# Attention with mixture of experts on one core: the row of maxima by a transfer within SBUF, and a new order on four engines

## Chip, cores and metric

One core of a Trainium2 chip runs the whole program. The metric is the device time of one execution in microseconds (us); lower is better.

## What is computed

x has 4 x 512 rows of 512 values. First cross attention over 4 x 8 = 32 heads of 64 rows each, with the context as key and as value, is added to x. Then a layer of 8 experts (2 for each row) and a shared expert is added. The change touches only the first part:

```python
s = SCALE * jnp.log(k_length.astype(jnp.float32))[:, None, None, None]
attn = jnp.einsum('bhdq,bhdk->bhqk', qh, kh)
attn = jax.nn.softmax(s * attn, axis=-1)
out = jnp.einsum('bhqk,bhdk->bhdq', attn, vh)
...
x = x + _L0_xcond_ref(_layernorm(x, axis=-1), ctx_2048, ctx_2048, itok_B_779_1933)
```

## The kernel before

Two blocks run one after the other: `attention_block`, then `experts_block`. In the first a head is (i, p): i is a pair of heads (a tile of 128 rows), p is 0 or 1; h = 2i + p counts heads. Each engine has a program of its own, written out by hand: a prologue, then `step(i, p)` for every head, the first eight steps and the last four unrolled and the rest in a loop. Semaphores alone bind the engines; each engine takes its instructions strictly in its order.

A score is made of a high and a low part. k_hl holds keys' high part in its upper 64 partitions and the low part below; q_hi holds the query's high part twice. q_lo holds the query's low part in partitions 0 to 63, and in partition 64 a row with the negated maximum of each query, which k_h1, with a row of ones there, adds to all scores, so that the exponent never overflows. Without the maxima nothing of the head's low scores can be computed.

What the engines do for a head in a step:
- GpSimd, `queries(i, p)`: from the statistics (mv, made by VectorE) in three short instructions (L303, L305, L308) rstd; then k_hl's low part (L319), q_f (L323), q_lo (L327). `pair(i)` is its order: queries(i + 1, 1), add_attention(i - 1) (L336, adds attn to x1), queries(i + 2, 0), tile_sigma(i - 1) (L303 to L308 again).
- ScalarE, `step`: numerators of head h - 1 (L409), exponents of h + 1 (L400, two halves), `highs` of h + 3: k_hl (L382), q_hi (L385), k_h1 (L387); `max_row` of h + 2 (L391); for p = 0 tile_norm, for p = 1 tile_copy.
- TensorE, `step`: scores_high of h + 1 (L659), max_scores of h + 2, first half (L639), scores_low of h + 1 (L667), weigh_values of h, chunk 0 (L683), max_scores second half, chunks 1 to 3, then `spread_row` of h + 2 (L647): four small matmuls that turn the four columns of maxima into one row of PSUM.
- VectorE, `step`: turn_sums of h - 1 (L533), take_max of h + 2, first half (L524), head_stats of h + 3 (L505, L510), take_max second half; for p = 0 normalize(i - 1) (L538, L541, L547, the attn product); for p = 1 tile_stats(i - 1) (L553, L556, of x1 after the addition), tile_turn(i - 3) (L50) and values(i + 1) (L518).
- SyncE issues all transfers.

A step makes maxima in two halves, since ps_max holds two chunks: max_scores of the second half waits until take_max has read the first.

Of the kernel before, what the change touches and what calls it, by code (L numbers as in the profile page):

```python
# [25 lines left out]
ALU = mybir.AluOpType  # L26
ACT = mybir.ActivationFunctionType
AX = mybir.AxisListType
F32 = mybir.dt.float32
# [63 lines left out]
def attention_block(nc, ctx, dims, dram, keep):  # L93
# [39 lines left out]
    gate_sb = sb("gate_sb", [E, L])  # L133
    neg_ident = sb("neg_ident", [P, P], F32R)
    zeros_f = sb("zeros_f", [P, L])
# [41 lines left out]
    max_taken = sem("max_taken")  # L177
    row_ready = sem("row_ready")
    row_made = sem("row_made")
    v_made = sem("v_made")  # L180
# [195 lines left out]
    def _(act):  # L376
        def highs(i, p):

            act.wait_ge(k_landed[p], 32 * (i + 1))
            if not isinstance(i, int) or i >= 1:  # L380
                act.wait_ge(s_ready, 2 * (2 * i + p - 1))
            nc.scalar.activation(k_hl[p][:, :], kd[p][:, :], ACT.Copy).then_inc(khi_made, 1)  # L382
            act.wait_ge(rstd_made, 2 * i + p + 1)
            act.wait_ge(x_landed[p], 32 * (i + 1))
            nc.scalar.activation(q_hi[p][:, :], xd[p][:, :], ACT.Identity, scale=rstd[p][:, 0:1],  # L385
                                 bias=rstd[p][:, 1:2]).then_inc(qhi_made, 1)
            nc.scalar.activation(k_h1[p][0:DH, :], kd[p][0:DH, :], ACT.Copy).then_inc(kh1_made, 1)  # L387

        def max_row(i, p):
            act.wait_ge(row_ready, 2 * i + p + 1)  # L390
            nc.scalar.activation(q_lo[p][DH:DH + 1, :], ps_max[0:1, 0, :], ACT.Copy).then_inc(row_made, 1)  # L391

# [31 lines left out]
        def step(i, p, b):  # L424

            if within(i, p, -1):
                numerators(*((i - 1, 1) if p == 0 else (i, 0)))
            if within(i, p, 1):
                exponents(*((i, 1) if p == 0 else (i + 1, 0)))
            if within(i, p, 3):  # L430
                highs(*((i + 1, 1) if p == 0 else (i + 2, 0)))
            if within(i, p, 2):
                max_row(i + 1, p)
            if p == 0 and within(i, p, -4):
                tile_norm(i - 2, b)
            if p and within(i, p, -7):
                tile_copy(i - 3)
# [4 lines left out]

        act.wait_ge(consts_made, 1)
        highs(0, 0)
        act.wait_ge(len_cast, 1)
        nc.scalar.activation(len_ln[:, :], len_f[:, :], ACT.Ln).then_inc(len_logged, 1)
        highs(0, 1)
        act.wait_ge(gate_turned, 1)
        nc.scalar.activation(gate_t[:, :, :], ps_o[1][:, 0:KC * E].rearrange("p (c e) -> p c e", c=KC),
# [3 lines left out]
        exponents(0, 0)  # L453
        highs(1, 0)
        max_row(0, 1)
        for i in range(4):
# [29 lines left out]
    def _(dve):  # L486
# [10 lines left out]
        for p in range(2):  # L497
            nc.vector.tensor_scalar(k_h1[p][DH:DH + 1, :], zeros_f[DH:DH + 1, :], 1.0, None,
                                    ALU.add).then_inc(consts_made, 1)
        dve.wait_ge(ident_made, 1)  # L500
        nc.vector.tensor_scalar(neg_ident[:, :], ident[:, :], -1.0, None, ALU.mult).then_inc(consts_made, 1)

# [19 lines left out]
        def take_max(i, p, half):  # L522
            dve.wait_ge(max_ready, 2 * (2 * i + p) + half + 1)
            nc.vector.tensor_reduce(qmax[p][:, 2 * half:2 * half + 2], ps_max[:, :, :], AX.X,  # L524
                                    ALU.max).then_inc(max_taken, 1)
# [57 lines left out]
        def step(i, p, b, turns):  # L583

            if within(i, p, -1):
                turn_sums(*((i - 1, 1) if p == 0 else (i, 0)))
            if within(i, p, 2):
                take_max(i + 1, p, 0)
            if within(i, p, 3):
                head_stats(*((i + 1, 1) if p == 0 else (i + 2, 0)))  # L590
            if within(i, p, 2):
                take_max(i + 1, p, 1)
            if p == 0 and within(i, p, -1):
                normalize(i - 1)
            if p and within(i, p, -2):
                tile_stats(i - 1)
            if p and within(i, p, -7):
                tile_turn(i - 3, 1 - b)
            if p and within(i, p, 1):
                values(i + 1, 1 - b, turns + b)  # L600

# [27 lines left out]
    def _(pe):  # L629
        def max_scores(i, p, half):  # L630

            pe.wait_ge(klo_made, 2 * i + p + 1)
            pe.wait_ge(qhi_made, 2 * i + p + 1)
            if half or p or not isinstance(i, int) or i >= 1:
                pe.wait_ge(max_taken, 2 * (2 * i + p) + half)
            if half == 0 and (p or not isinstance(i, int) or i >= 1):
                pe.wait_ge(row_made, 2 * i + p)
            for j in range(2):
                last = nc.tensor.matmul(ps_max[:, j, :], q_hi[p][:, bass.ts(2 * half + j, P)], k_hl[p][:, :],  # L639
                                        start=True, stop=True)  # L640
            last.then_inc(max_ready, 1)

        def spread_row(i, p):

            pe.wait_ge(max_taken, 2 * (2 * i + p) + 2)
            for c in range(KC):
                last = nc.tensor.matmul(ps_max[0:1, 0, bass.ts(c, P)], qmax[p][:, c:c + 1], neg_ident[:, :], start=True,  # L647
                                        stop=True)
            last.then_inc(row_ready, 1)

# [3 lines left out]
        def scores_high(i, p):  # L654

            if p or not isinstance(i, int) or i >= 1:
                pe.wait_ge(exp_done, 2 * (2 * i + p))
            for c in range(KC):
                nc.tensor.matmul(ps_s[:, c, :], chunk_keys(k_hl[p], c, P), q_hi[p][:, :], start=True, stop=False)  # L659

        def scores_low(i, p):

            pe.wait_ge(row_made, 2 * i + p + 1)
            pe.wait_ge(kh1_made, 2 * i + p + 1)
# [23 lines left out]
        def step(i, p, b, turns):  # L688

            following = (i, 1) if p == 0 else (i + 1, 0)  # L690
            if within(i, p, 1):
                scores_high(*following)
            if within(i, p, 2):
                max_scores(i + 1, p, 0)
            if within(i, p, 1):
                scores_low(*following)
            weigh_values(i, p, b, [0])
            if within(i, p, 2):
                max_scores(i + 1, p, 1)
            weigh_values(i, p, b, [1, 2, 3])  # L700
            if within(i, p, 2):
                spread_row(i + 1, p)

        pe.wait_ge(ident_made, 1)
        pe.wait_ge(consts_made, 7)
        max_scores(0, 0, 0)
# [5 lines left out]
        max_scores(0, 0, 1)  # L712
        spread_row(0, 0)
        scores_high(0, 0)
        max_scores(0, 1, 0)
        scores_low(0, 0)
        max_scores(0, 1, 1)
        spread_row(0, 1)
        for i in range(4):
# [9 lines left out]

        pe.wait_ge(row_made, NH)  # L730
        for q in range(dims["early_logits"]):
# [810 lines left out]
```

## Time and profile before

| | us |
|---|---|
| median of 3 runs (lowest, highest) | 692.52 (691.81, 692.8) |
| the profiled execution | 692.92 |
| its span, first to last instruction | 690.9 |

| engine | busy us over the span | share |
|---|---|---|
| TensorE (matmul) | 643.7 | 93% |
| TensorE (weight load) | 521.9 | 76% |
| VectorE | 573.7 | 83% |
| ScalarE | 395.8 | 57% |
| GpSimd | 346.7 | 50% |

The profile is one execution. Busy time says how long an engine worked, not whether the end of the program waited for it. Attention ends at 263.7 us of the span, and the experts take the rest.

### The profile page before, as it was taken

Reading aid. Unit: us, or ns where it says so; the run is one execution under the profiler, and the core shown is the slowest. Engines: PE = TensorE matmul, PEld = TensorE weight load, DVE = VectorE, ACT = ScalarE, POOL = GpSimd, SP = SyncE. Lnnn points to the kernel's source line nnn. Section 1 sums busy time; section 2 is a strip of 40 time slices with the busy share of each in tenths; the row PEclk is TensorE's granted clock in tenths of the full one; section 3 lists DMA queues with packets and bytes.
Section 4 is the critical chain, followed back from the end, with each engine's and each line's share of the span. In section 5 each row is a group of like instructions: output and inputs, shape, how many; then the busy total and the mean of one; then the engine's idle time right before and its main releaser. Section 6 shows DMA issues by size and latency. Waiting matters only on the chain.

```text
span 690.9 us, 13079 instructions
## 1 busy us (share of the span) xinstructions
PE 643.7 (93%) x3644; PEld 521.9 (76%) x3644; DVE 573.7 (83%) x933; ACT 395.8 (57%) x568; POOL 346.7 (50%) x434
## 2 busy tenths in 40 slices
PE   3799999999999997999999999999999999999890
PEld 2466656666566624999999999999999999999880
DVE  5378899999999885887889989989899899895773
ACT  4577788878788773112265565565665665654100
POOL 5367878877787640064223534633435424212544
PEclk9999999999999999999999999999999999999995
DMA  6463444343443610302979999999999999963767
GB/s 205 130 199 108 130 129 131 115 141 116 145 129 117 221 64 28 127 1 65 253 226 308 290 305 285 288 305 294 285 298 297 297 294 288 296 207 104 248 210 273
DMA packets 90846, 137.34 MB, mean 199 GB/s; under 512 B 11096, under 2 KB 51032, under 8 KB 90816
## 3 DMA queue, kind: packets, MB, share of 16 engines
q1 hardware_dynamic: 83456, 112.84, 53.1%
q0 software_dynamic: 7360, 24.12, 10.5%
q8 instruction: 15, 0.25, 0.2%
q14 instruction: 15, 0.12, 0.1%
HBM read 99.70 MB, written 20.97 MB: 175 GB/s over the span
## 4 chain that ended last, share of the span: by engine, by line
PE 54%; DVE 4%; DMA 1%; issue 1%; POOL 0%; ACT 0%; POOLq 0%; DVEq 0%; ACTq 0%
PE ps_h L1404 12%; PE ps_h L1405 12%; PE ps_h L1406 12%; PE ps_y L1421 6%; PE ps_y L1422 6%; PE ps_y L1423 6%; DMA xt<-ys 1%; DVE x L1324 1%; PE ps_y L1431 1%; DVE x_lo L1147 1%; DVE g_f L1160 0%; DVE g_hi L1165 0%; DVE top_i L1198 0%; DVE xt L50 0%; DVE g_lo L1167 0%
## 5 line engine op out<-in xcount | busy, mean ns | idle before, releaser
L1404 PE MATMUL ps_h<-x_hi,w_hi 128*128 128x256 f32 x744 | 210.6, 283 | 2.0 <-DVE x_lo L1147 2.0
L1405 PE MATMUL ps_h<-x_lo,w_hi 128*128 128x256 f32 x744 | 210.1, 282 | 0.0
L1406 PE MATMUL ps_h<-x_hi,w_lo 128*128 128x256 f32 x744 | 209.2, 281 | 0.0
L1404 PEld LDWEIGHTS ps_h<-x_hi,w_hi 128*128 128x128 f32 x744 | 134.4, 181 | 3.8 <-DVE x_lo L1147 2.2
L1405 PEld LDWEIGHTS ps_h<-x_lo,w_hi 128*128 128x128 f32 x744 | 134.2, 180 | 1.2
L1406 PEld LDWEIGHTS ps_h<-x_hi,w_lo 128*128 128x128 f32 x744 | 134.9, 181 | 0.0
L683 PE MATMUL ps_o<-probs,v_t 128*128 128x512 f32 x256 | 120.1, 593 | 0.0
L1013 POOL DMA_INDIRECT ys<-y_sb,slots_out x46 | 50.5, 1099 | 88.2 <-ACT y_sb L1089 74.2
L524 DVE TENSOR_REDUCE qmax<-ps_max 128x2 fp32r<-128x1024 f32 x64 | 78.3, 1224 | 17.1 <-PE ps_max L639 14.8
L86 DVE TENSOR_TENSOR w_lo<-w_f,w_hi 128x1408 fp32r<-128x1408 f32 x50 | 79.0, 1617 | 1.1 <-ACT w_hi L75 0.3
L1078 ACT ACTIVATE silu<-ps_h 128x256 f32<-128x256 f32 (+1 forms) x93 | 33.7, 371 | 78.7 <-PE ps_h L1406 77.7
L683 PEld LDWEIGHTS ps_o<-probs,v_t 128*128 128x128 f32 x256 | 48.8, 190 | 36.1 <-issue 32.1
L400 ACT ACTIVATE probs<-ps_s,s_pair 128x1024 f32<-128x1024 f32 x64 | 67.8, 1110 | 12.2 <-PE ps_s L667 8.2
L1421 PE MATMUL ps_y<-w_hi,g_hi 128*128 128x512 f32 x186 | 74.1, 398 | 0.4 <-DVE g_lo L1167 0.3
L1422 PE MATMUL ps_y<-w_lo,g_hi 128*128 128x512 f32 x186 | 73.1, 393 | 0.0
L1423 PE MATMUL ps_y<-w_hi,g_lo 128*128 128x512 f32 x186 | 72.5, 390 | 0.0
L75 ACT ACTIVATE w_hi<-w_f 128x1408 fp32r<-128x1408 f32 x50 | 68.4, 1378 | 5.5 <-DMA w_f<-in_L_ffn_w_dram 4.8
L639 PE MATMUL ps_max<-k_hl,q_hi 128*128 128x512 f32 x128 | 52.0, 488 | 18.8 <-POOL k_hl L319 9.0
L1072 ACT ACTIVATE x_hi<-xt 128x512 fp32r<-128x512 f32 x62 | 38.2, 630 | 54.1 <-DVE xt L50 53.8
L1089 ACT ACTIVATE y_sb<-ps_y,slots_out 128x512 f32<-128x512 f32 x46 | 31.7, 689 | 64.2 <-PE ps_y L1423 59.6
L1003 POOL DMA_INDIRECT x_rows<-xn,slots_in x46 | 49.4, 1075 | 26.5 <-POOL slots_in L999 19.5
L639 PEld LDWEIGHTS ps_max<-k_hl,q_hi 128*128 128x128 f32 x128 | 22.6, 198 | 42.4 <-issue 29.9
(148 smaller groups left out, 1182.3 us busy)
## 6 DMA issues: line engine op xcount, KB each, us to landing
w_f<-in_L_ffn_w_dram SPq DMA_DIRECT2D x46, 704.0 KB, 4.3
w_f<-in_L_ffn_w_dram SPq DMA_DIRECT2D x23, 512.0 KB, 4.8
xt<-x_rows SPq DMA_DIRECT2D x184, 64.0 KB
xd<-in_x_dram SPq DMA_DIRECT2D x64, 128.0 KB, 2.6
kd<-in_ctx_dram SPq DMA_DIRECT2D x64, 128.0 KB, 2.6
xt<-ys SPq DMA_DIRECT2D x12, 512.0 KB, 5.7
w_f<-in_L_ffn_w_dram SPq DMA_DIRECT2D x23, 192.0 KB, 5.9
k_rows<-in_ctx_dram SPq DMA_DIRECT2D x64, 64.0 KB, 2.0
```

What stands on the lines that cost most here:

```text
L75: nc.scalar.activation(hi[:, :, :], f[:, :, :], ACT.Copy).then_inc(made, 1)
L86: nc.vector.tensor_tensor(lo[:, :, :], f[:, :, :], hi[:, :, :].bitcast(F32), ALU.subtract).then_inc(made, 1)
L400: nc.scalar.activation(probs[p][:, c, :], ps_s[:, c, :], ACT.Exp, scale=s_pair[:, bass.ts(i, 1)]).then_inc(exp_done, 1)
L524: nc.vector.tensor_reduce(qmax[p][:, 2 * half:2 * half + 2], ps_max[:, :, :], AX.X, ALU.max).then_inc(max_taken, 1)
L639: last = nc.tensor.matmul(ps_max[:, j, :], q_hi[p][:, bass.ts(2 * half + j, P)], k_hl[p][:, :], start=True, stop=True)
L683: last = nc.tensor.matmul(ps_o[p][:, :], v_t[b][:, c, p:p + 2, :], probs[p][:, c, :], start=c == 0, stop=c == KC - 1)
L1404: nc.tensor.matmul(acc, hi[:, c, cols], x_hi[b][:, c, :], start=c == 0, stop=False)
L1405: nc.tensor.matmul(acc, hi[:, c, cols], x_lo[b][:, c, :], start=False, stop=False)
L1406: last = nc.tensor.matmul(acc, lo[:, c, cols], x_hi[b][:, c, :], start=False, stop=c == KC - 1)
L1421: nc.tensor.matmul(ps_y[j][:, :], g_hi[0:r, m, tokens], hi[0:r, m, :], start=m == 0, stop=False)
L1422: nc.tensor.matmul(ps_y[j][:, :], g_hi[0:r, m, tokens], lo[0:r, m, :], start=False, stop=False)
L1423: last = nc.tensor.matmul(ps_y[j][:, :], g_lo[0:r, m, tokens], hi[0:r, m, :], start=False, stop=m == MH - 1)
```

## The change

- The row of maxima no longer goes over TensorE, PSUM and ScalarE. ScalarE's `max_row` issues a transfer from qmax (128 partitions, 4 values each) to the row in partition 64 of q_lo, when both halves of the maxima are taken. `spread_row` and `neg_ident` are gone. The row holds the maxima with their sign, and k_h1's row is -1 instead of 1.
- The row's element 4q + c comes from partition q, column c, so max_scores takes its queries strided (`chunk_keys`), as scores_high takes keys.
- take_max of the first half waits for the transfer of two heads earlier, which reads the same qmax.
- VectorE's step: normalize (p = 0) and values (p = 1) come right behind turn_sums; tile_stats comes ahead of the second take_max.
- TensorE's step: chunk 0 of the values, maxima, chunk 1, low scores, chunk 2, maxima, chunk 3. scores_high waits for the first exponent at chunk 0 and for the second at chunk 2.
- ScalarE: k_h1 is made after the transfer's issue.

```diff
-    row_ready = sem("row_ready")
-    row_made = sem("row_made")
+    row_landed = [sem(f"row_landed{p}") for p in range(2)]
...
-        def highs(i, p):
+        def key_high(i, p):
 
             act.wait_ge(k_landed[p], 32 * (i + 1))
             if not isinstance(i, int) or i >= 1:
                 act.wait_ge(s_ready, 2 * (2 * i + p - 1))
             nc.scalar.activation(k_hl[p][:, :], kd[p][:, :], ACT.Copy).then_inc(khi_made, 1)
+
+        def query_high(i, p):
+
             act.wait_ge(rstd_made, 2 * i + p + 1)
             act.wait_ge(x_landed[p], 32 * (i + 1))
             nc.scalar.activation(q_hi[p][:, :], xd[p][:, :], ACT.Identity, scale=rstd[p][:, 0:1],
                                  bias=rstd[p][:, 1:2]).then_inc(qhi_made, 1)
+
+        def added_key(i, p):
+
             nc.scalar.activation(k_h1[p][0:DH, :], kd[p][0:DH, :], ACT.Copy).then_inc(kh1_made, 1)
 
         def max_row(i, p):
-            act.wait_ge(row_ready, 2 * i + p + 1)
-            nc.scalar.activation(q_lo[p][DH:DH + 1, :], ps_max[0:1, 0, :], ACT.Copy).then_inc(row_made, 1)
+            act.wait_ge(max_taken, 2 * (2 * i + p) + 2)
+            act.sem_inc(act_passed, 1)
+            act.dma_start(q_lo[p][DH:DH + 1, :].bitcast(F32), qmax[p][:, :].bitcast(F32)).then_inc(row_landed[p], 16)
+
+        def highs(i, p):
+
+            key_high(i, p)
+            query_high(i, p)
 
         def exponents(i, p):
             if not isinstance(i, int) or i >= 1:
@@ -431,6 +441,8 @@
                 highs(*((i + 1, 1) if p == 0 else (i + 2, 0)))
             if within(i, p, 2):
                 max_row(i + 1, p)
+            if within(i, p, 3):
+                added_key(*((i + 1, 1) if p == 0 else (i + 2, 0)))
             if p == 0 and within(i, p, -4):
...
         highs(0, 0)
+        added_key(0, 0)
...
         for p in range(2):
-            nc.vector.tensor_scalar(k_h1[p][DH:DH + 1, :], zeros_f[DH:DH + 1, :], 1.0, None,
+            nc.vector.tensor_scalar(k_h1[p][DH:DH + 1, :], zeros_f[DH:DH + 1, :], -1.0, None,
                                     ALU.add).then_inc(consts_made, 1)
-        dve.wait_ge(ident_made, 1)
-        nc.vector.tensor_scalar(neg_ident[:, :], ident[:, :], -1.0, None, ALU.mult).then_inc(consts_made, 1)
...
         def take_max(i, p, half):
             dve.wait_ge(max_ready, 2 * (2 * i + p) + half + 1)
+            if half == 0 and (not isinstance(i, int) or i >= 1):
+                dve.wait_ge(row_landed[p], 16 * i)
             nc.vector.tensor_reduce(qmax[p][:, 2 * half:2 * half + 2], ps_max[:, :, :], AX.X,
                                     ALU.max).then_inc(max_taken, 1)
 
@@ -584,20 +599,20 @@
 
             if within(i, p, -1):
                 turn_sums(*((i - 1, 1) if p == 0 else (i, 0)))
+            if p == 0 and within(i, p, -1):
+                normalize(i - 1)
+            if p and within(i, p, 1):
+                values(i + 1, 1 - b, turns + b)
             if within(i, p, 2):
                 take_max(i + 1, p, 0)
             if within(i, p, 3):
                 head_stats(*((i + 1, 1) if p == 0 else (i + 2, 0)))
+            if p and within(i, p, -2):
+                tile_stats(i - 1)
             if within(i, p, 2):
                 take_max(i + 1, p, 1)
-            if p == 0 and within(i, p, -1):
-                normalize(i - 1)
-            if p and within(i, p, -2):
-                tile_stats(i - 1)
             if p and within(i, p, -7):
                 tile_turn(i - 3, 1 - b)
-            if p and within(i, p, 1):
-                values(i + 1, 1 - b, turns + b)
...
-            if half == 0 and (p or not isinstance(i, int) or i >= 1):
-                pe.wait_ge(row_made, 2 * i + p)
             for j in range(2):
-                last = nc.tensor.matmul(ps_max[:, j, :], q_hi[p][:, bass.ts(2 * half + j, P)], k_hl[p][:, :],
+                last = nc.tensor.matmul(ps_max[:, j, :], chunk_keys(q_hi[p], 2 * half + j, P), k_hl[p][:, :],
                                         start=True, stop=True)
             last.then_inc(max_ready, 1)
 
-        def spread_row(i, p):
-
-            pe.wait_ge(max_taken, 2 * (2 * i + p) + 2)
-            for c in range(KC):
-                last = nc.tensor.matmul(ps_max[0:1, 0, bass.ts(c, P)], qmax[p][:, c:c + 1], neg_ident[:, :], start=True,
-                                        stop=True)
-            last.then_inc(row_ready, 1)
-
         def chunk_keys(k, c, rows):
             return k[0:rows, c:L:KC]
 
         def scores_high(i, p):
 
-            if p or not isinstance(i, int) or i >= 1:
-                pe.wait_ge(exp_done, 2 * (2 * i + p))
             for c in range(KC):
+                if c % 2 == 0 and (p or not isinstance(i, int) or i >= 1):
+                    pe.wait_ge(exp_done, 2 * (2 * i + p) - 1 + c // 2)
                 nc.tensor.matmul(ps_s[:, c, :], chunk_keys(k_hl[p], c, P), q_hi[p][:, :], start=True, stop=False)
 
         def scores_low(i, p):
 
-            pe.wait_ge(row_made, 2 * i + p + 1)
+            pe.wait_ge(row_landed[p], 16 * (i + 1))
             pe.wait_ge(kh1_made, 2 * i + p + 1)
...
             following = (i, 1) if p == 0 else (i + 1, 0)
             if within(i, p, 1):
                 scores_high(*following)
+            weigh_values(i, p, b, [0])
             if within(i, p, 2):
                 max_scores(i + 1, p, 0)
+            weigh_values(i, p, b, [1])
             if within(i, p, 1):
                 scores_low(*following)
-            weigh_values(i, p, b, [0])
+            weigh_values(i, p, b, [2])
             if within(i, p, 2):
                 max_scores(i + 1, p, 1)
-            weigh_values(i, p, b, [1, 2, 3])
-            if within(i, p, 2):
-                spread_row(i + 1, p)
+            weigh_values(i, p, b, [3])
...
-        spread_row(0, 0)
         scores_high(0, 0)
         max_scores(0, 1, 0)
         scores_low(0, 0)
         max_scores(0, 1, 1)
-        spread_row(0, 1)
```

How VectorE's instructions moved, for step (2, 1), the part of step (3, 0) up to its head_stats, and the semaphores that they wait for. x1 is the sum that GpSimd's addition makes. Before:

```order
L553 BN_STATS stats2<-x1 128x6 [waits rstd2_made,x1_made]
L556 BN_AGGR mv2<-stats2 128x2 [waits stats2_raw]
L518 STREAM_TRANSPOSE v_t1<-k_rows1 128x2x4x32 [waits pv_done,k_rows_landed1]
L533 STREAM_TRANSPOSE sums_t<-ps_o1 64x512 [waits recip_made,pv_done]
L524 TENSOR_REDUCE qmax0<-ps_max 128x2 [waits max_ready]
L505 BN_STATS stats1<-xd1 128x6 [waits x_landed1]
```

and with the change:

```order
L568 BN_STATS stats2<-x1 128x6 [waits rstd2_made,x1_made]
L571 BN_AGGR mv2<-stats2 128x2 [waits stats2_raw]
L539 TENSOR_REDUCE qmax1<-ps_max 128x2 [waits max_ready]
L548 STREAM_TRANSPOSE sums_t<-ps_o1 64x512 [waits recip_made,pv_done]
L553 RECIPROCAL recip_col<-sums_t 128x16 [waits sums_turned]
L556 STREAM_TRANSPOSE recip<-recip_col 128x512 [waits recip_made]
L562 TENSOR_TENSOR attn<-numer,recip 128x512 [waits x1_made,numer_made,recip_made]
L539 TENSOR_REDUCE qmax0<-ps_max 128x2 [waits row_landed0,max_ready]
L518 BN_STATS stats1<-xd1 128x6 [waits x_landed1]
```

Between the statistics of x1 and those of the next head now stand a reduction and the three instructions of normalize; values stand ahead of this piece. From i = 3 on tile_turn (L50) stands in both.

ScalarE, step (3, 1) from the second exponent on, before:

```order
L400 ACTIVATE probs0<-ps_s,s_pair 128x1024 [waits s_ready]
L382 ACTIVATE k_hl0<-kd0 128x512 [waits s_ready,k_landed0]
L385 ACTIVATE q_hi0<-xd0,rstd0 128x512 [waits x_landed0,rstd_made]
L387 ACTIVATE k_h10<-kd0 64x512
L391 ACTIVATE q_lo1<-ps_max 1x512 [waits row_ready]
```

and with the change:

```order
L410 ACTIVATE probs0<-ps_s,s_pair 128x1024 [waits s_ready]
L380 ACTIVATE k_hl0<-kd0 128x512 [waits s_ready,k_landed0]
L386 ACTIVATE q_hi0<-xd0,rstd0 128x512 [waits x_landed0,rstd_made]
L396 DMA q_lo1<-qmax1 1x128x4 [waits max_taken]
L391 ACTIVATE k_h10<-kd0 64x512
```

The row is now issued as a transfer behind q_hi, and k_h1 follows it.

## Rows read from the trace of the kernel before

**Rows 1.** Busy time by stretch: us, then each engine (instructions), clock, DMA share, GB/s.
```profile
57.00:232.00 175.00, 169.72 (x590) 108.13 (x590) 161.06 (x221) 141.63 (x194) 138.88 (x199) 1.00 0.42 127
```

**Rows 2.** Who waited for whom, 57 to 232 us: total, times, longest.
```profile
PE ps_max L639 <- ACT q_lo L391: 4.5, 12, 0.4
...
POOL var_e L303 <- DVE mv L510: 0.2, 1, 0.2
```

**Rows 3.** The instructions of line 336, 57 to 232 us.
```profile
L336 POOL TENSOR_TENSOR x<-x,attn x12: 1273/1278/1282, 65.5 to 222.2; 128x512 f32 x12
```

**Rows 4.** GpSimd in order of time: start, us, engine, line, operation.
```profile
116.86 0.22 POOL L303 TENSOR_SCALAR var_e<-mv 128x1 f32<-128x1 f32 x1 [0.22 <-DVE mv L510]
...
119.78 0.97 POOL L323 TENSOR_SCALAR q_f<-xd,rstd 64x512 f32<-64x512 f32 x1 [0.22 <-POOL k_hl L319]
...
122.47 1.28 POOL L336 TENSOR_TENSOR x<-x,attn 128x512 f32 x1 [0.29 <-issue]
...
125.56 1.30 POOL L319 TENSOR_TENSOR k_hl<-kd,k_hl 64x512 fp32r<-64x512 f32 x1
127.07 0.76 POOL L323 TENSOR_SCALAR q_f<-xd,rstd 64x512 f32<-64x512 f32 x1 [0.22 <-POOL k_hl L319]
```

**Rows 5.** VectorE in order of time, 123 to 135 us.
```profile
123.04 0.18 DVE L510 BATCH_NORM_AGGREGATE mv<-stats 128x2 f32<-128x6 f32 x1 [0.16 <-DVE stats L505]
123.33 1.23 DVE L524 TENSOR_REDUCE qmax<-ps_max 128x2 fp32r<-128x1024 f32 x1
124.47 0.68 DVE L553 BATCH_NORM_STATS2 stats<-x 128x6 f32 x1
...
125.51 1.17 DVE L50 STREAM_TRANSPOSE x_turned<-x_blocks 128x512 f32<-128x512 f32 x1
126.55 1.13 DVE L518 STREAM_TRANSPOSE v_t<-k_rows 128x256 f32<-128x256 f32 x2
...
131.74 0.24 DVE L538 RECIPROCAL recip_col<-sums_t 128x16 f32<-128x16 f32 x1
...
132.76 1.58 DVE L547 TENSOR_TENSOR attn<-numer,recip 128x512 f32<-128x512 f32 x1
134.37 0.72 DVE L533 STREAM_TRANSPOSE sums_t<-ps_o 64x512 f32<-64x512 f32 x1
```

**Rows 6.** VectorE and GpSimd near the end of attention.
```profile
243.31 0.69 DVE L547 TENSOR_TENSOR attn<-numer,recip 128x512 f32<-128x512 f32 x1
...
244.09 2.58 POOL L336 TENSOR_TENSOR x<-x,attn 128x512 f32<-128x512 f32 x1 [3.14 <-DVE attn L547]
...
246.71 0.69 DVE L553 BATCH_NORM_STATS2 stats<-x 128x6 f32<-128x512 f32 x1 [0.42 <-POOL x L336]
```

**Rows 7.** TensorE in order of time, at the start of attention.
```profile
25.95 0.59 PE L647 MATMUL ps_max<-neg_ident,qmax 128*1 128x128 f32 x4 [1.32 <-DVE qmax L524]
...
28.15 1.05 PE L639 MATMUL ps_max<-k_hl,q_hi 128*128 128x512 f32 x2
```

**Rows 8.** GpSimd and TensorE in the last pairs.
```profile
236.27 1.28 POOL L336 TENSOR_TENSOR x<-x,attn 128x512 f32<-128x512 f32 x1 [0.17 <-issue]
...
240.98 1.10 PE L667 MATMUL ps_s<-q_lo,k_h 96*128 96x512 f32 x4
```

**Rows 9.** Transfers by what they move, attention: issuing queue, count, KB, us to landing.
```profile
k_rows<-in_ctx_dram SPq DMA_DIRECT2D x64, 64.0 KB, 2.0
...
len_i<-in_itok_B_dram SPq DMA_DIRECT2D x1, 2.0 KB, 2.6
```

**Rows 10.** ScalarE and TensorE in order of time, 118 to 124 us.
```profile
118.23 0.81 ACT L385 ACTIVATE q_hi<-xd,rstd 128x512 fp32r<-128x512 f32 x1 [0.89 <-POOL rstd L308]
...
120.86 1.10 PE L667 MATMUL ps_s<-q_lo,k_h 96*128 96x512 f32 x4
...
121.70 2.12 ACT L400 ACTIVATE probs<-ps_s,s_pair 128x1024 f32<-128x1024 f32 x2 [0.20 <-PE ps_s L667]
123.70 0.63 ACT L382 ACTIVATE k_hl<-kd 128x512 fp32r<-128x512 f32 x1
```

More of the change, by code:

```diff
@@ L133, in attention_block @@
     gate_sb = sb("gate_sb", [E, L])
-    neg_ident = sb("neg_ident", [P, P], F32R)
     zeros_f = sb("zeros_f", [P, L])
@@ L447, in _ @@
         highs(0, 1)
+        added_key(0, 1)
         act.wait_ge(gate_turned, 1)
@@ L454, in _ @@
         highs(1, 0)
+        added_key(1, 0)
         max_row(0, 1)
@@ L692, in step @@
                 scores_high(*following)
+            weigh_values(i, p, b, [0])
             if within(i, p, 2):
                 max_scores(i + 1, p, 0)
+            weigh_values(i, p, b, [1])
             if within(i, p, 1):
                 scores_low(*following)
-            weigh_values(i, p, b, [0])
+            weigh_values(i, p, b, [2])
             if within(i, p, 2):
                 max_scores(i + 1, p, 1)
-            weigh_values(i, p, b, [1, 2, 3])
-            if within(i, p, 2):
-                spread_row(i + 1, p)
+            weigh_values(i, p, b, [3])
         pe.wait_ge(ident_made, 1)
-        pe.wait_ge(consts_made, 7)
+        pe.wait_ge(consts_made, 6)
         max_scores(0, 0, 0)
@@ L728, in _ @@
             step(i, 1, i % 2, i // 2)
-        pe.wait_ge(row_made, NH)
+        pe.wait_ge(max_taken, 2 * NH)
         for q in range(dims["early_logits"]):
```

## The prediction

> **What bounds the kernel now.** I read the times by stretch first, then who waits for whom, then two engines in order of time over one pair of heads. The change touches only the attention stage, the first 263.7 us of the profiled execution. TensorE is busy 169.72 of the 175 us of its steady stretch, VectorE 161.06, GpSimd only 138.88 [rows 1]. By busy share GpSimd is the last engine one would suspect. The waits say otherwise: in those 175 us GpSimd waited for another engine once, for 0.2 us [rows 2]; the rest of its idle time lies between its own instructions. An engine that never waits for others sets the pace. Its additions to x1 (L336), one for each pair, start from 65.5 to 222.2 us, 12 of them [rows 3]: 156.7/11 = 14.245 us for a pair. That is GpSimd's own program, gaps included. TensorE's wait of 4.5 us for ScalarE's row (L391), 12 times [rows 2], lies in the shadow of it.
>
> VectorE is nearly full too (92%), with only short gaps. The reader should see what it has to deliver to GpSimd and what it gets from it: head_stats (mv) starts a queries call, and the addition (L336) feeds tile_stats (L553).
>
> **The change, part by part.**
>
> *spread_row and ScalarE's copy go.* Four small matmuls and one activation a head. They are off the path in the steady stretch, since GpSimd does not wait for them: 0. The transfer that takes their place starts once both take_max are done and q_hi is made.
>
> *normalize earlier, and values earlier.* By themselves moves within VectorE's program: no instruction is added. What matters is what stands between tile_stats and the next head_stats for p = 0.
>
> *tile_stats ahead of the second take_max.* This closes a loop of one pair. VectorE's statistics of head (i+1, 1) start GpSimd's queries call; in its program the addition for tile i-1 follows; that releases tile_stats(i-1) on VectorE; and behind it VectorE now has the second take_max, tile_turn, turn_sums, normalize and the first take_max before it reaches the statistics that start GpSimd's next turn. Sum it.
>
> GpSimd's part: from var_e at 116.86 to the end of the addition at 122.47 + 1.28 = 123.75, which is 6.89 us. In it q_f (L323) took 0.97 where it takes 0.76 when no attn product is running beside it [rows 4]; in the new order attn comes later in GpSimd's turn, so 6.68.
>
> VectorE's part, from start to start [rows 5]: tile_stats 1.04 (124.47 to 125.51), take_max 1.14 (123.33 to 124.47), tile_turn 1.04 (125.51 to 126.55), turn_sums 0.72 + 0.03, reciprocal and transposition 1.02 (131.74 to 132.76), the first take_max 1.14, head_stats 1.02 (0.68, a gap of 0.16, 0.18). That is 7.15 without attn. The attn product takes 1.58 + 0.03 beside a long GpSimd instruction [rows 5], 0.69 when GpSimd is idle [rows 6]. In the new turn it comes some 5.2 us behind the end of the addition, where GpSimd has the last 0.3 us of q_lo and then short instructions: I take 0.95, nearer to the row with an idle GpSimd.
>
> The two crossings: 0.2 us from mv to var_e [rows 4]; from the addition to VectorE 0.04 (244.09 + 2.58 = 246.67, then 246.71) [rows 6], or 0.2 as in the other direction.
>
> Low 6.68 + 7.15 + 0.72 + 0.24 = 14.79; high 6.89 + 7.15 + 1.61 + 0.40 = 16.05; taken 6.68 + 7.15 + 0.95 + 0.24 = **15.02 us a pair, 0.78 over 14.245**. Before, the same loop had no second take_max, and no normalize, in it, but values (1.13): 6.89 + 7.15 - 1.14 - 1.02 + 1.13 + 0.40 = 13.4 us, under GpSimd's own turn; so it did not show. Twelve additions lie in the steady stretch, and the first pair after the start is partly held: 12.5 x 0.78 = **+9.7 us**.
>
> *Start.* At head 2 the maxima's matmuls start at 28.15, behind the spread at 25.95 and four score matmuls (2.20 us later) [rows 7]. Now these four run before the second maximum is taken. A chunk of values stands ahead instead (0.8 us). I count 0.9 us there and something less for the next head: **-1.5 us** (0 to -2.5).
>
> *Tail.* In the last pairs the addition ends at 236.27 + 1.28 = 237.55 and the last low score matmuls start at 240.98 [rows 8], 3.4 us later. Now between them stand tile_stats 1.04, take_max 1.22, and the transfer, 2.6: 4.9 with the crossings. **+1.6 us** (0 to 2.5).
>
> *The transfer.* Transfers that SyncE issues land after 2.0 us for 64 KB and 2.6 us for 2 KB [rows 9]. I take 2.0 to 2.6 for this one of 2 KB, issue included; the trace has none that ScalarE issues. Whether it delays anything: count from the end of mv of (i+1, 1). GpSimd's rstd is done 1.5 us later (0.2, and the time from var_e at 116.86 to the start of q_hi at 118.23 less a crossing), ScalarE's q_hi, 0.81, at about 2.4 [rows 4, 10]. Then comes the transfer L, then the low scores, of which the first exponent starts 0.84 behind their beginning, 2.12 for both exponents, 0.63 for the next k_hl copy and two crossings: 6.4 + L. GpSimd wants that copy for its k_hl (L319), which starts 1.81 us behind the end of the addition (125.56 - 123.75): at 0.2 + 6.68 + 1.81 = 8.7. So a transfer of up to 2.3 us is hidden. At 2.6 it is not quite. By the Trainium skill, "DMA: Bandwidth & Descriptors", section Anatomy of one DMA, a transfer costs about 2.0 us plus its bytes over 436,000 per us, most of it the receipt of the write; by that estimate 2 KB take 2.0 us and nothing is lost. The row of 2.6 us for 2 KB is against it, and this is why I keep late rows as a rival.
>
> *added_key behind the row, the halved wait of scores_high, the strided maxima matmuls, one constant less:* 0. ScalarE has idle time ahead of q_hi (0.89 us at 118.23); four matmuls with strided weights, of 96 rows, take 1.10 us in all [rows 10], so the four of the maxima can take little more than that in their new form, on a TensorE that then waits for GpSimd and VectorE. Were that cover gone, it would be some 0.2 us a head.
>
> **Sum:** 9.7 - 1.5 + 1.6 = +9.8 us on an execution of 692.92 us, whose span is 690.9. That execution is 0.4 above the median of the runs, 692.52; so I forecast **702.3 us**, 1.4% slower.
>
> **Rivals.**
>
> *Late rows.* If issue and landing on ScalarE come to 2.9 us instead of 2.3, the k_hl copy and so GpSimd's turn come up to 0.6 us later in each pair: 7.5 us more, 706 to 711. For it: the 2.6 us row and transfers for loads and stores that share the engines. Against: rows of 2.0 us.
>
> *GpSimd keeps the pace (faster).* If the addition is done before VectorE comes to tile_stats, nothing waits and GpSimd's turn loses only the 0.21 us of a disturbed q_f: 12.5 x 0.21 = 2.6, and 1.5 at the start: 688.4 us. It decides from the point at which the loop is shorter than 14.03 us. For it: in the trace before, tile_stats never waited for the addition. Against: the low end of my sum is 14.79, and all its terms are measured.
>
> *VectorE is the bound (faster).* Its busy time is 161.06 of 175 us, 13.1 of 14.245 us a pair, and with the gaps that two statistics need (0.16 each, three a pair) and some between others it could shrink to some 13.8 us: 12.5 x 0.45 = 5.6, and 1.5: 685.4 us. Against it: GpSimd's 14.245. The Trainium skill's "Perfetto Trace Analysis", Identifying the Most-Contended Engine, calls the engine with the highest occupancy the one to relieve, TensorE judged by its weight loads; by that VectorE (92% here, weight loads 108.13 of 175 us, 62%) sets the pace and this rival holds. The wait rows speak against it.
>
> *No change:* the addition is done in time, q_f stays disturbed, and what the start gives the tail takes: 692.5.
>
> **How the numbers follow.** A measurement of this kernel tells about 0.2% (1.4 us) from no change. Forecast 0.60, late rows 0.22, GpSimd keeps the pace 0.09, VectorE the bound 0.03, no change 0.05, and 0.01 slower in another way. Slower 0.83, same 0.05, faster 0.12. The forecast's own range is 14.79 x 12 pairs with the best start (+6.6 - 2.5 + 0: 696.6) up to about 15.3 a pair (706). With late rows the range reaches 711. The end of 16.05 a pair is left out, since attn and q_f cannot both be disturbed and crossings slow in every turn. 696 to 711 holds about 8 in 10.
>
> **What would show it.** In the profile after: the addition (L336) every 15.0 us; VectorE idle about 1 us before tile_stats (L568), released by the addition; GpSimd idle 0.5 to 1 us once a pair, before var_e, released by mv; q_f at 0.76 throughout; attn near 1 us. The row transfer lands in 2.0 to 2.6 us, and TensorE's waits for it are short. Wrong would be: no wait at tile_stats; or a period still at 14.2; or k_hl on GpSimd waiting for ScalarE's copy, which is the late row.

## The result and the profile after

| | before | after |
|---|---|---|
| median (lowest, highest) of 4 runs each, us | 692.16 (690.81, 692.8) | 709.78 (709.11, 713.02) |
| span of the profiled execution, us | 690.9 | 707.3 |
| granted TensorE clock, whole span | 0.985 | 0.979 |

The changed kernel is slower: ratio 1.0266, 95% interval 1.0231 to 1.0302. 702.3 us had been forecast, with 696 to 711.

The additions to x1 (now L334), one for each pair of heads, which show the pace of the attention stage, in order of time:

```profile
52.62 1.26 POOL L334 TENSOR_TENSOR x<-x,attn 128x512 f32<-128x512 f32 x1 [2.38 <-DMA x<-in_x_dram]
70.46 1.29 POOL L334 TENSOR_TENSOR x<-x,attn 128x512 f32 x1 [0.28 <-issue]
...
84.95 1.28 POOL L334 TENSOR_TENSOR x<-x,attn 128x512 f32 x1 [0.29 <-issue]
...
234.62 1.27 POOL L334 TENSOR_TENSOR x<-x,attn 128x512 f32 x1 [0.29 <-issue]
...
249.44 1.26 POOL L334 TENSOR_TENSOR x<-x,attn 128x512 f32<-128x512 f32 x1 [0.17 <-issue]
262.45 2.59 POOL L334 TENSOR_TENSOR x<-x,attn 128x512 f32<-128x512 f32 x1 [9.14 <-DVE attn L562]
269.73 2.59 POOL L334 TENSOR_TENSOR x<-x,attn 128x512 f32<-128x512 f32 x1 [2.10 <-DVE attn L562]
```

From 84.95 to 234.62 lie ten pairs: 14.97 us each, where [rows 3] gave 14.245. The second addition stands at 65.45 in the trace before, the 13th at 222.25 and the last at 251.54. So the loss has three pieces: 70.46 - 65.45 = 5.0 us by the second addition, 164.16 - 156.80 = 7.4 in the eleven pairs between, 35.11 - 29.29 = 5.8 in the last three. The later stages give 1.8 back (the span is 16.4 longer).

The waits from 57 to 232 us, total, times, longest:

```profile
POOL var_e L301 <- DVE mv L523: 11.8, 11, 1.1
DVE stats L568 <- POOL x L334: 10.1, 11, 0.9
...
PEld ps_s L672 <- DMA q_lo<-qmax: 6.8, 14, 0.8
...
POOL k_hl L317 <- ACT k_hl L380: 2.2, 2, 1.9
```

[Rows 2] had no wait of VectorE for the addition, and one of 0.2 us of GpSimd for mv. Both now come once a pair. GpSimd's wait for ScalarE's copy came only twice: late rows are not a matter of the steady turn (a turn is the work of one pair). Busy time of the engines in that stretch:

```profile
57.00:232.00 175.00, 163.06 (x471) 105.39 (x470) 144.99 (x209) 120.59 (x164) 129.98 (x186) 0.99 0.40 119
```

Against [rows 1] every engine is less busy. No engine's own work is the bound here; a loop between two of them fits the pace. Here it is in order of time:

```profile
144.82 1.27 POOL L334 TENSOR_TENSOR x<-x,attn 128x512 f32 x1 [0.29 <-issue]
...
146.25 0.69 DVE L568 BATCH_NORM_STATS2 stats<-x 128x6 f32 x1 [0.91 <-POOL x L334]
...
147.20 1.23 DVE L539 TENSOR_REDUCE qmax<-ps_max 128x2 fp32r<-128x1024 f32 x1
...
148.34 1.13 DVE L50 STREAM_TRANSPOSE x_turned<-x_blocks 128x512 f32<-128x512 f32 x1
...
151.28 0.86 DVE L562 TENSOR_TENSOR attn<-numer,recip 128x512 f32<-128x512 f32 x1
...
153.20 0.68 DVE L518 BATCH_NORM_STATS2 stats<-xd 128x6 f32<-128x512 f32 x1
...
154.41 0.22 POOL L301 TENSOR_SCALAR var_e<-mv 128x1 f32<-128x1 f32 x1 [1.07 <-DVE mv L523]
```

VectorE waits 0.91 for the addition, runs without a gap to the statistics (tile_stats to var_e: 154.41 - 146.25 = 8.16), and GpSimd waits 1.07 for them. From var_e at 154.41 to the end of the next addition (159.79 + 1.27) it is 6.65 us, and the crossing to VectorE takes 0.16: together 14.97, the whole pair.

What the forecast had not seen stands at the start and at the end. TensorE, VectorE and the issuing queues, at the three rows that land latest:

```profile
20.25 0.69 DVE L518 BATCH_NORM_STATS2 stats<-xd 128x6 f32<-128x512 f32 x1 [3.94 <-DMA xd<-in_x_dram]
21.14 2.10 PE L672 MATMUL ps_s<-q_lo,k_h 96*128 96x512 f32 x4 [4.75 <-DMA q_lo<-qmax]
...
42.08 0.43 SPq L259 DMA_DIRECT2D x<-in_x_dram  x1
...
46.72 0.48 ACTq L396 DMA_DIRECT2D q_lo<-qmax  x1
...
54.02 2.10 PE L672 MATMUL ps_s<-q_lo,k_h 96*128 96x512 f32 x4 [4.39 <-DMA q_lo<-qmax]
...
245.64 0.48 ACTq L396 DMA_DIRECT2D q_lo<-qmax  x1
...
252.08 2.09 PE L672 MATMUL ps_s<-q_lo,k_h 96*128 96x512 f32 x4 [3.42 <-DMA q_lo<-qmax]
```

and the 32 row transfers together:

```profile
L396 ACTq DMA_DIRECT2D q_lo<-qmax x32: 476/477/547, 15.1 to 258.1; - x32
...
DMA to landing us min/median/max: 1.9/2.2/7.3
```

The median row lands 2.2 us after its issue. The three late ones were issued behind large loads on another queue: the halves of x1, 2 MB each, issued at 8.86 and 42.08 and landing after 10.3 to 10.5 us, and the experts' weights (four transfers of 704, 704, 512 and 192 KB), issued from 242.95 to 245.26. The row issued at 46.72 took 7.3 us. The packets by queue (packets, MB, share of the 16 DMA engines) show where: q1 is SyncE's queue, q10 is that of the rows, 144 packets for each. From 46.7 to 50.7 us q10 moved nothing:

```profile
q1 hardware_dynamic: 754, 1.49, 103.8%
```

and from 50.7 to 52 us

```profile
q1 hardware_dynamic: 173, 0.28, 96.0%
q10 hardware_dynamic: 112, 0.00, 6.7%
```

The other 32 packets moved by 53.2 us, and the row landed at 54.0. So the row waited ahead of its own packets for most of the time. A row issued at 40.30, ahead of the 2 MB, had all its 144 packets moved from 41.5 to 42.5. What the late row does to everybody, by windows (columns as in [rows 1]):

```profile
50.00:54.00 4.00, 0.00 (x0) 0.00 (x0) 0.36 (x2) 0.00 (x0) 1.50 (x2) 0.83 0.98 239
54.00:57.50 3.50, 3.48 (x7) 2.21 (x7) 1.30 (x4) 2.13 (x3) 1.06 (x3) 0.50 0.36 104
```

For 4 us the DMA engines are 98% busy and TensorE does nothing; in the next 3.5 us its granted clock is 0.50, the level of 1.2 GHz, and four low score matmuls take 2.10 us, not 1.3 to 1.5 as in the steady turns. This late row is paid for twice.

### The profile page after: what moved, and what is told of

The parts are those of the page before. It is cut to its first block, busy times and chain, and to the rows that moved or that the text cites. A ratio compares the mean times of both kernels' runs of the same rounds, so it can differ in the third digit from the quotient of the medians.

```text
span 707.3 us, 12883 instructions
## 1 busy us (share of the span) xinstructions
PE 645.5 (91%) x3516; PEld 523.4 (74%) x3516; DVE 564.5 (80%) x932; ACT 375.5 (53%) x536; POOL 343.5 (49%) x434
## 4 chain that ended last, share of the span: by engine, by line
PE 52%; DVE 4%; issue 1%; DMA 1%; POOL 0%; ACT 0%; POOLq 0%; DVEq 0%; ACTq 0%
PE ps_h L1407 11%; PE ps_h L1408 11%; PE ps_h L1409 11%; PE ps_y L1424 6%; PE ps_y L1425 6%; PE ps_y L1426 6%; DMA xt<-ys 1%; DVE x L1327 1%; PE ps_y L1434 1%; DVE g_hi L1168 1%; DVE g_f L1163 0%; DVE g_lo L1170 0%; DVE x_lo L1150 0%; DVE top_i L1201 0%; DVE xt L50 0%
## 5 line engine op out<-in xcount | busy, mean ns | idle before, releaser
L688 PE MATMUL ps_o<-probs,v_t 128*128 128x512 f32 x256 | 133.3, 606 | 0.0
L410 ACT ACTIVATE probs<-ps_s,s_pair 128x1024 f32<-128x1024 f32 x64 | 67.8, 1110 | 49.7 <-PE ps_s L672 27.8
L652 PEld LDWEIGHTS ps_max<-k_hl,q_hi 128*128 128x128 f32 x128 | 36.6, 318 | 64.6 <-issue 32.4
L652 PE MATMUL ps_max<-k_hl,q_hi 128*128 128x512 f32 x128 | 61.6, 565 | 22.9 <-POOL k_hl L317 18.6
L672 PE MATMUL ps_s<-q_lo,k_h 96*128 96x512 f32 x128 | 46.8, 491 | 12.9 <-DMA q_lo<-qmax 12.8
```

Of the source, the lines that this page charges most:

```text
L410: nc.scalar.activation(probs[p][:, c, :], ps_s[:, c, :], ACT.Exp, scale=s_pair[:, bass.ts(i, 1)]).then_inc(exp_done, 1)
L652: last = nc.tensor.matmul(ps_max[:, j, :], chunk_keys(q_hi[p], 2 * half + j, P), k_hl[p][:, :], start=True, stop=True)
L688: last = nc.tensor.matmul(ps_o[p][:, :], v_t[b][:, c, p:p + 2, :], probs[p][:, c, :], start=c == 0, stop=c == KC - 1)
```

## Experiments

The kernel before, on the chips of the experiments, took 692.93 us (first four) and 693.15 to 693.17 (the others), 0.8 to 1.0 more than beside the changed kernel, which was not run again there. Differences from its 709.78 us are uncertain by about as much. Intervals are 95%.

### 1. VectorE's order alone

The kernel before, with VectorE's new step:

```diff
             if within(i, p, -1):
                 turn_sums(...)
+            if p == 0 and within(i, p, -1):
+                normalize(i - 1)
+            if p and within(i, p, 1):
+                values(i + 1, 1 - b, turns + b)
...
+            if p and within(i, p, -2):
+                tile_stats(i - 1)
             if within(i, p, 2):
                 take_max(i + 1, p, 1)
...
```

> The kernel before, with VectorE's new order alone; the row still goes over TensorE and ScalarE. Theory L (the loop statistics, queries, addition, tile_stats, second take_max, normalize, first take_max): the additions come every 15.0 us instead of 14.245, VectorE waits for the addition or its like once a pair, and the time is 8 to 12 us above the kernel before (700 to 704). Theory R (the loss comes from the transfer's rows that land late; the order costs nothing): within 2 us of the kernel before.

Measured: 703.96 us, ratio 1.0161 (1.0118 to 1.0204). The additions come 15.05 us apart (66.26 to 231.76, eleven pairs), and the same two waits stand in its trace from 100 to 200 us:

```profile
POOL var_e L303 <- DVE mv L510: 7.5, 7, 1.1
...
DVE stats L553 <- POOL x L336: 3.4, 6, 0.8
```

The whole loss of the steady turn comes with the order, with no row transfer in the kernel. The second addition is only 0.8 us later than in the kernel before, and the last three pairs take 1.1 us more.

### 2. Statistics of the head first

The changed kernel, with head_stats directly behind turn_sums in every step, and normalize behind the first take_max; tile_stats stays ahead of the second.

```diff
-            if p == 0 and within(i, p, -1):
-                normalize(i - 1)
+            if within(i, p, 3):
+                head_stats(*((i + 1, 1) if p == 0 else (i + 2, 0)))
             if p and within(i, p, 1):
                 values(i + 1, 1 - b, turns + b)
             if within(i, p, 2):
                 take_max(i + 1, p, 0)
-            if within(i, p, 3):
-                head_stats(*((i + 1, 1) if p == 0 else (i + 2, 0)))
+            if p == 0 and within(i, p, -1):
+                normalize(i - 1)
```

> The changed kernel, with head_stats as the first thing behind turn_sums in both steps, and normalize behind the first take_max; tile_stats stays ahead of the second take_max. Theory L: the statistics no longer stand behind normalize and a take_max, the loop falls to 6.68 + 1.04 + 1.14 + 1.04 + 0.75 + 1.02 + 0.24 = 11.9 us and GpSimd's own turn sets the pace again: 14.03 to 14.25 us a pair, about 9 us under the changed kernel (699 to 702), the late rows left. Theory R alone: no difference from the changed kernel (709 to 710).

Measured: 702.54 us, 1.0145 (1.0101 to 1.0189), 7.2 less than the change. 84.35 to 242.91 are eleven pairs of 14.41 us, and GpSimd's wait for mv is gone. The pair stays above the 14.03 to 14.25 expected; VectorE now waits for the loads of xd in most pairs (7.9 us in 11 waits from 57 to 232 us), and whether that makes the difference was not tried. The late rows at both ends are still there, with 4.86, 4.19 and 3.29 us.

### 3. The second half of x1 in four slices

```diff
                 for half in head_rows:
                     sp.dma_start(kd[p][half, :], ...)
+                if isinstance(i, int) and i in (2, 3):
+                    n = NT // 2 + 2 * (2 * i + p - 4)
+                    load_x1(slice(n, n + 2), x1_later)
...
-        load_x1(slice(NT // 2, NT))
```

> The changed kernel, with the second load of x1 (2 MB) as four loads of 512 KB behind those of heads 4 to 7. Theory R (a row's transfer queues behind the bytes of that load, 7.3 us to landing instead of 2.2): the wait of TensorE of 4.4 us at 54 us of the span goes or falls under 1 us, and the time is 3 to 5 us under the changed kernel (705 to 707); the period of a pair stays at 14.96 us. Theory L alone: no difference.

Measured: 709.07 us, 1.0239 (1.0196 to 1.0282): a miss. The one wait of 4.39 us became three, of 1.35, 0.91 and 0.82; nothing was won that can be measured. Behind slices of 512 KB a row still comes late, by less. The first half of x1 stayed one load of 2 MB, and with it a wait of 5.14 us for the row near 21 us.

### 4. The transfer alone

The changed kernel with both old orders, VectorE's and TensorE's.

> The changed kernel with VectorE's and TensorE's orders as before, so the transfer alone with ScalarE's part. Theory R: three late rows (start, second load of x1, weights) cost about what they cost in the changed kernel, 8 to 11 us over the kernel before in all, at a period of 14.25. Theory T (the old order of TensorE wants the row 1.7 us earlier than the new one, right behind the first maxima, so every row is late): a period of about 15.0 us, and 15 us or more over the kernel before (707 to 715), with a wait of TensorE for the row in each head.

Measured: 705.9 us, 1.0194 (1.0151 to 1.0237), between the two expectations, with 14.39 us a pair (68.94 to 227.24, eleven pairs). So the transfer costs 13 us by itself and little of it in the steady turn: the second addition is 3.5 us later than before, the eleven pairs take 1.5 more, and the last three pairs 6.9. The parts cost 11 and 13 us alone and 17 together, so they share some slack.

### 5 to 8. Large loads cut up

5 loads the weights in eleven slices behind the loads of pairs 6 to 11:

```diff
+                if i >= 6:
+                    weight_slice(2 * i + p - 12)
...
-        for n, w in enumerate((dram["sw1"], dram["sw3"], dram["sw2"])):
-            load_part(sp, weights, n, w, w_landed[n])
```

> The changed kernel, whose weights for the experts (704, 704, 512 and 192 KB, five transfers in a row behind the last pair's loads) are loaded in eleven slices of 132 to 256 KB, one behind each head's loads of pairs 6 to 11 (SyncE's loop is written out for it). Theory late row (the last three pairs cost 5 us more because row 31 or its neighbour lands behind those transfers and TensorE waits 3.4 us for it): no row takes over 3.5 us behind 230 us, the wait of 3.4 us near 252 us goes, and the kernel takes 703 to 706 us, 4 to 6 less than the change. Theory tail order (the end is longer because VectorE's order there is worse, whatever the row does): the wait goes, another takes its place, and the time stays within 1 us of 709.8.

Measured: 706.75 us, 1.0211 (1.018 to 1.0242). The wait near 252 us is gone, and from the 13th addition (234.65) to the 15th (257.41) it takes 22.8 us instead of 27.8. Of these 5 us, 3 to 4 reach the time. The weights were four transfers, not the five of the expectation.

6 loads x1 tile by tile, 256 KB each, the first issued at 35.56 us:

```diff
+                if p and i >= 2:
+                    load_x1(i - 2)
...
-        load_x1(slice(0, NT // 2))
...
-        load_x1(slice(NT // 2, NT))
```

> The changed kernel, whose two transfers of 2 MB for x1 are sixteen of 256 KB, one behind each pair's loads from pair 2 on, so that none is under way when the first rows go (SyncE's and GpSimd's loops are written out for it). Theory late row: the waits of 4.75 us near 21 us and of 4.39 us near 54 us both go, the second addition comes 4 to 5 us earlier, and the time is 704 to 706. Theory shared slack (the three slices of 512 KB of the run before gave nothing, since what is waited for once is then waited for in small pieces): the waits come back in pieces of 1 us, and the time is 708 to 710.

Measured: 700.61 us, 1.0117 (1.0098 to 1.0137), 9.2 less than the change. The second addition starts at 60.90, 9.6 us earlier than after the change and 4.6 earlier than before it: the expectation was too small. VectorE's wait of 3.94 us for xd, which stood behind the same load, went as well. Here, unlike in 3, no load of x1 is under way at the first rows: the first addition already starts 6.1 us earlier (46.57 instead of 52.62), 2.38 of which it had waited for the second half. So a part of the 9.6 us belongs to the first half of x1, which 3 had left alone. What its place, the size of 256 KB and the second half do each was not tried apart.

7 has both, and VectorE's order of 2:

> The changed kernel with the first head's statistics ahead in VectorE's steps (702.5 us alone), with x1 in sixteen tiles and with the weights in eleven slices. If the three large bursts are what is left of the loss (14.3 us a pair is 0.05 over before), 702.5 minus 4 to 5 at the start and minus 4 to 6 at the end: 691 to 695 us, within 2 us of before. If slices give nothing: 701 to 703 us.

Measured: 693.83 us, 1.0013 (0.9993 to 1.0033): the loss against the kernel before is gone, to within 0.7 us. The slices alone bring 8.7 us here (702.54 in 2).

8 is the control, the kernel before with the slices of 5 and 6:

> The kernel before with the same slices of x1 and of the weights, and nothing else. It has no transfer of a row that could queue behind them, so theory late row says 0 to -3 us (only the statistics at the start wait for a large load, 5.0 us near 21 us): 689 to 693 us. If the slices help by themselves as much as they do in the changed kernel (over 6 us), rows were not what waited.

Measured: 688.98 us, 0.9937 (0.9918 to 0.9956). The slices bring 4.2 us without any row transfer, more than the 3 expected, and 8.7 with it and the order of 2. So 7 is level with the kernel before only because it has the slices: against this control the transfer and the order of 2 still cost 4.9 us.

### 9. VectorE's order put back

The change with VectorE's old step, TensorE's new one kept.

> The changed kernel with VectorE's step in its old order, the row's transfer and TensorE's new order kept. Theory loop alone (the chain through VectorE's new order is the loss of the steady turn): the wait of GpSimd for mv goes and the pair is back at 14.3 us, 699 to 703. Theory coupled (TensorE now wants the first chunk of values ahead of the maxima, and the turn of the values is the last thing in the old order, so TensorE, then the maxima, then the next statistics wait for it): 15.5 to 16.5 us a pair, 715 to 730, TensorE's wait at the first values is for v_t.

Measured: 737.64 us, 1.0643 (1.0606 to 1.0679), more than either theory gave: 17.3 us a pair (88.08 to 226.75, eight pairs). Waits from 57 to 232 us:

```profile
DVE qmax L539 <- PE ps_max L652: 43.2, 31, 3.9
...
PE ps_o L688 <- DVE v_t L531: 22.3, 9, 2.9
```

and busy times, clock (0.91) and DMA share of that stretch:

```profile
57.00:232.00 175.00, 147.67 (x412) 99.51 (x411) 125.95 (x184) 106.85 (x144) 115.96 (x164) 0.91 0.34 103
```

TensorE's new order wants the first chunk of values ahead of the maxima, and the old VectorE order turns the values last. TensorE waits up to 2.9 us for v_t, VectorE for the maxima behind it, and the mean granted clock falls to 0.91. This fits the second expectation, that values have to move with this TensorE order; a run with values alone moved was not made.

### 10. The tile's statistics put back

```diff
-            if p and within(i, p, -2):
-                tile_stats(i - 1)
             if within(i, p, 2):
                 take_max(i + 1, p, 1)
+            if p and within(i, p, -2):
+                tile_stats(i - 1)
```

> The changed kernel with the tile's statistics (which wait 0.9 us a pair for GpSimd's addition) put back behind the second maxima, all else kept. Theory loop: the wait for the addition goes or moves off the path, but the second maxima no longer stand behind it while the statistics of the head still stand behind normalize and values: 14.6 to 15.0 us a pair instead of 14.96, 705 to 710. Theory this wait is the loss: 14.25 us a pair, 699 to 702.

Measured: 712.49 us, 1.0291 (1.0249 to 1.0332): no gain, 15.05 us a pair. VectorE no longer waits for the addition, but:

```profile
DVE qmax L539 <- PE ps_max L652: 24.9, 24, 3.3
...
POOL var_e L301 <- DVE mv L523: 12.1, 11, 1.3
```

VectorE now waits for maxima, and GpSimd for mv as long as before. There is a second way around: statistics, GpSimd's k_hl, TensorE's maxima, take_max, and through tile_turn, turn_sums, normalize and the first take_max to the next statistics. In this trace it runs around without slack: statistics at 154.30, GpSimd's var_e at 155.51 behind a wait of 1.07 us, k_hl at 156.94, TensorE's maxima at 158.35, VectorE's take_max at 159.23 behind a wait of 0.87, and the take_max of one pair earlier at 144.25, 14.98 us before. So it is as long as the one through the addition. What both share, and what 2 removed, is normalize and the first take_max ahead of head_stats.

### 11. Old orders with slices

> The row's transfer with the old orders of VectorE and TensorE (705.9 alone), and x1 and the weights in slices. Theory late row: the transfer costs nothing once no large load is ahead of it, so this comes to 689 to 692 us, as the kernel before with the same slices (689.0). If the transfer itself costs time in the steady turn (issue and 2.2 to 2.7 us landing against two copies and four small matrix products), 693 to 697.

Measured: 693.41 us, 1.002 (0.9995 to 1.0044), at the lower edge of the second expectation. Against 4 the slices bring 12.5 us, three times what they bring without the transfer, so some 8 of the transfer's 13 us are rows behind large loads. Against 8 (689.0) 4.4 us remain; the pair takes 14.53 us instead of 14.16, and TensorE waits for the row again and again; with the slices the median row lands after 2.6 us. From 57 to 232 us:

```profile
PEld ps_s L683 <- DMA q_lo<-qmax: 14.7, 18, 1.7
PE ps_s L683 <- DMA q_lo<-qmax: 12.8, 19, 1.3
```

### 12. A better order, with slices

The change with all slices; VectorE's step is, for p = 0, turn_sums, head_stats, take_max, normalize, take_max; for p = 1, turn_sums, values, head_stats, take_max, tile_turn, take_max, tile_stats.

> The changed kernel with all slices and another order of VectorE: in the first head's step statistics, maxima, normalize, maxima; in the second head's step values, statistics, maxima, turn of the blocks, maxima, tile statistics. Of the 14.65 us a pair of the kernel with the statistics first and slices, what is left over GpSimd's 14.2 is put down to the tile's statistics, which still wait for the addition ahead of the second maxima. If so 14.2 to 14.4 a pair and 688 to 692 us; if it is the rows, which land 2.7 us after their issue there, 693 to 695.

Measured: 687.86 us, 0.9953 (0.9924 to 0.9982), the lowest median here and 0.5% faster than the kernel before. 74.85 to 218.71 are ten pairs of 14.39 us. Whether it is faster than 8 (688.98) these runs don't tell.

## The prediction against the runs

**GpSimd's 14.245 us as the pace before, and a loop in its place:** right. The pair was put at 15.02 us (6.68 on GpSimd, 8.10 on VectorE, 0.24 for crossings) and takes 14.97 (6.65, 8.16 and 0.16); VectorE's idle time before tile_stats is 0.91 (about 1 was said), GpSimd's before var_e 1.07 (0.5 to 1). q_f takes 0.76 and attn 0.86 (0.95 was taken). Experiment 1 shows the same turn with the order alone. Counted over 12.5 pairs the term was +9.7; it measured +7.4 over the eleven pairs from the second addition on. The pair ahead of them stands in the 5.0 us of the start.

**"tile_stats ahead of the second take_max ... closes a loop of one pair":** this step named one of two ways around that are equally long. The loop through the addition is there, with the two waits it should have. But with tile_stats put back (10) the pair still takes 15.05, over a loop through TensorE's maxima that the prediction did not sum. What costs is what stands ahead of head_stats on both: with that moved (2) the turn falls to 14.41.

**Start, taken as -1.5 us (0 to -2.5):** failed, in sign too. It measured +5.0; the order alone (1) gives 0.8 there, the transfer alone (4) 3.5. I compared TensorE's instructions and gave the row 2.0 to 2.6 us, while loads of 2 MB stood ahead of the rows of the first turns. Those loads were in the trace before; the wait for the first of them was there too, in VectorE's statistics:

```profile
21.18 0.69 DVE L505 BATCH_NORM_STATS2 stats<-xd 128x6 f32<-128x512 f32 x1 [5.03 <-DMA xd<-in_x_dram]
```

**Tail, taken as +1.6 us (0 to 2.5):** right in sign, mis-sized. It measured +5.8, of which 5 us go when the weights' four transfers no longer stand ahead of the row (5).

**The transfer, 2.0 to 2.6 us:** right for the median, 2.2, and not for the largest, 7.3. The Trainium skill, "DMA: Bandwidth & Descriptors", Anatomy of one DMA, gave 2.0 us as an estimate. Its fit is of transfers that GpSimd issues; the median of these rows, which ScalarE issues, is 0.2 over it. In the same page, section Queues, rings and completion order, it is said that the write of a transfer's semaphore lands only after all earlier writes of that DMA engine, in whatever queue. The order of landings in the trace agrees: issued 46.72, landed 7.3 later at 54.0, while the 2 MB issued at 42.08 took 10.3 to 10.5, to about 52.5. But most of the delay is not in that last write, since the row's own packets moved only from 50.7 to 53.2 us. The section's other rule, that DMA engines take turns between queues packet by packet, would by my reading have let a row of 2 KB pass. In the first 4 us behind this row's issue the trace shows no such turn for it, and why stays open. The forecast drew on neither.

**Rivals.** Late rows had the right cause with the wrong place: not 0.6 us in each pair, but three bursts, at 21, 54 and 252 us. By its own sign (k_hl waiting for ScalarE's copy) it did not happen in the steady turn. It named 706 to 711, and 709.8 lies there, but by another sum. The forecast's own terms ended at 706, so it is partly luck that the stated range, stretched to 711 for this rival, holds the result. GpSimd keeps the pace and no change fell with the 15 us pair. VectorE as the bound fell too: it is busy 144.99 of 175 us. The Trainium skill's rule of the highest occupancy ("Perfetto Trace Analysis", Identifying the Most-Contended Engine), with TensorE judged by its weight loads (105.39 of 175 us), would have VectorE relieved first. What shortened the turn by 0.56 us a pair (2) was a move that took no work off any engine.

## What to carry to other kernels

When an order changes, sum every way around between the engines, not only the one that the change seems to close, and put what starts the slowest engine's next turn first. A small transfer on the critical path can be priced by the loads in flight at its issue, also on another queue: look for large loads issued in the 10 us ahead of it, and move them away or cut them up first. Judge such a kernel against the kernel before with the same cuts (8), or the cuts hide what the change costs. Unrolled starts and ends need this look of their own, since the steady turn shows nothing of them.

## What the runs showed of the hardware

- A 2 KB transfer that ScalarE issues takes 0.48 us of its queue and lands 1.9 to 7.3 us later (median 2.2). With x1 and the weights in slices (7, 11 and 12) the median is 2.6 or 2.7 us and the largest 3.6 to 4.2.
- Behind a 2 MB load on SyncE's queue none of the 144 packets of a row moved in the first 4 us after its issue; ahead of that load all of them had moved 2.2 us after the issue.
- After waits of 4.39 and 3.42 us (to 54.02 and 252.08) TensorE comes back at a granted clock of 0.50 (the level of 1.2 GHz), and four matmuls take 2.10 and 2.09 us. In 2, after a wait of 3.29 us, the same four take 1.33. With waits of up to 2.9 us for v_t in most pairs (9) the mean of the stretch is 0.91.
- Cutting two 2 MB loads and four of the weights into pieces, issued at other times, made the kernel before 4.2 us faster (8), with no other change.
